# A weight load is issued ahead of the first row moves on the SyncE queue

**Profiler page.** One profiled execution on the slowest core, in us unless ns is written; L12 is line 12 of the kernel. 1 busy time (PEld: TensorE's weight loads), 2 busy tenths in 40 slices (PEclk: granted clock), 3 DMA queues, 4 the chain that ended last, 5 costly groups with the idle time before them and its releaser, 6 DMA issues.

```text
span 254.6 us, 6074 instructions; the slowest of 8 cores (249.1 to 254.6 us)
## 1 busy us (share of the span) xinstructions
PE 230.5 (91%) x2291; PEld 180.7 (71%) x2291; DVE 172.9 (68%) x477; ACT 98.8 (39%) x228; POOL 72.1 (28%) x120
## 2 busy tenths in 40 slices
PE   6699999989968796999999998989899899999994
PEld 2487589989745474678789654657776489999993
DVE  2579764254699972423787586877977458997776
ACT  2434652321355673586222355644533022122220
POOL 2849998300372000001110423583530100000000
PEclk9869999999999997699999999999999999999999
DMA  6599900000000074000000004684874003960000
GB/s 160 179 284 276 322 20 3 0 4 0 0 0 3 2 221 178 1 4 3 0 3 1 0 3 126 234 298 120 294 273 158 0 0 87 296 239 3 1 4 21
DMA packets 6877, 24.31 MB, mean 95 GB/s; under 512 B 1344, under 2 KB 1600, under 8 KB 6336
## 3 DMA queue, kind: packets, MB, share of 16 engines
q1 hardware_dynamic: 6560, 22.43, 27.4%
q10 hardware_dynamic: 288, 1.49, 2.1%
HBM read 23.70 MB, written 0.13 MB: 94 GB/s over the span
## 4 chain that ended last, share of the span: by engine, by line
PE 73%; DVE 12%; issue 6%; ACT 4%; POOL 2%; DMA 1%; POOLq 0%; ACTq 0%; DVEq 0%
PE psum L810 69%; DVE area L1587 5%; PE psum L829 2%; DMA X<-in_x_dram 1%; DVE area L1747 1%; DVE H L1879 1%; ACT area L727 1%; PE psum L963 1%; POOL area L2070 1%; POOL small_work L1916 1%; PE psum L1077 1%; ACT AT L496 1%; DVE area L1571 1%; ACT AT L490 1%; DVE small_work L1363 0%
## 5 line engine op out<-in xcount | busy, mean ns | idle before, releaser
L810 PE MATMUL psum<-area 128*64 128x65 f32 (+7 forms) x1264 | 96.4, 266 | 4.6 <-issue 2.5
L810 PEld LDWEIGHTS psum<-area 128*64 128x64 f32 (+5 forms) x1264 | 79.9, 140 | 19.8 <-issue 8.8
L1916 POOL TENSOR_TENSOR small_work<-small_work,pw 128x1 f32<-128x1 f32 (+1 forms) x16 | 9.2, 577 | 92.9 <-DVE small_work L1365 85.0
L1587 DVE TENSOR_REDUCE area<-psum 128x2 f32<-128x512 f32 x32 | 20.1, 674 | 6.8 <-PE psum L810 6.8
L810 PE MATMUL psum<-identb 128*128 128x512 bf16 x69 | 20.7, 422 | 3.8 <-POOL identb L2139 2.0
L786 ACT ACTIVATE area<-psum 128x128 f32<-128x128 f32 x34 | 9.4, 277 | 33.4 <-PE psum L810 32.3
L637 ACT ACTIVATE area<-psum 128x512 f32<-128x512 f32 x32 | 17.9, 597 | 8.8 <-PE psum L810 8.7
L810 PE MATMUL psum<-AT,w_mamba 128*128 128x128 f32 x128 | 15.7, 279 | 1.1 <-ACT AT L496 1.0
L1879 DVE SCALAR_TENSOR_TENSOR H<-psum,area,H 128x256 f32<-128x256 f32 x32 | 15.5, 484 | 1.3 <-DVE area L1873 0.2
L810 PEld LDWEIGHTS psum<-AT,w_mamba 128*128 128x128 f32 x128 | 14.8, 192 | 2.0 <-ACT AT L496 1.4
L1747 DVE TENSOR_REDUCE area<-psum 128x2 f32<-128x512 f32 x24 | 15.0, 682 | 1.7 <-PE psum L810 1.7
(11 more groups left out here) (283 smaller groups left out, 373.1 us busy)
## 6 DMA issues: line engine op xcount, KB each, us to landing
area<-in_experts_dram SPq DMA_DIRECT2D x31, 384.0 KB, 4.5
w_mamba<-in_mamba_dram SPq DMA_DIRECT2D x1, 2816.0 KB, 15.2
w_mamba<-in_mom_dram SPq DMA_DIRECT2D x1, 2440.0 KB, 12.5
w_fexp<-in_fexp_dram SPq DMA_DIRECT2D x1, 2056.0 KB, 21.8
w_w_in<-in_w_in_dram ACTq DMA_DIRECT2D x1, 1288.0 KB, 8.6
w_w_in<-in_experts_dram SPq DMA_DIRECT2D x3, 384.0 KB, 5.0
w_ctx<-in_ctx_dram SPq DMA_DIRECT2D x1, 512.0 KB, 5.0
w_rot<-in_rot_dram SPq DMA_DIRECT2D x1, 512.0 KB, 16.1
```

The lines of the kernel that those rows point to most:

```text
L810: return nc.tensor.matmul(out, lhsT, rhs, start=first, stop=last)
L1587: nc.vector.tensor_reduce(b.MX[:, i, h:h + 2], shaped(K.bank(("xs", i, g, p)), (2, T)), AX.X, ALU.max).then_inc(*K.step("vector", ("x_max" ...
L1916: nc.gpsimd.tensor_tensor(out, base, pw[:, 0:out.shape[-1]], ALU.pow).then_inc(*K.step("pool", name))
```

**Old kernel.**

| what | before |
|---|---|
| time, median of 3 runs | 255.65 us (254.65 to 256.16) |
| the profiled execution's own time | 256.38 us |
| its span, slowest core (core 2) | 254.6 us |
| spans of cores 0 to 7 | 252.5, 250.2, 254.6, 249.1, 250.7, 254.1, 249.7, 253.1 us |
| mean granted clock of cores 0 to 7 | 0.98, 0.986, 0.973, 0.993, 0.979, 0.973, 0.976, 0.966 |
| TensorE busy (core 2) | 230.5 us, 91% |
| VectorE busy (core 2) | 172.9 us, 68% |
| load of `mom`, issue to landing (core 2) | 12.5 us |

**Computes.**

```python
x = x + _L0_attn_ref(_layernorm(x), ...)    # state space mixer, then a gated MLP (gate, up, down)
x = x + _L0_xattn_ref(_layernorm(x), ctx, ...)  # rotary cross attention, 32 heads of 8
x = x + _L0_ffn_ref(_layernorm(x), ...)     # low rank experts
x = x + _L1_attn_ref(_layernorm(x), ...)    # mixture attention: 8 heads of 32, 6 memories
x = x + _L1_xattn_ref(_layernorm(x), ctx, ...)
x = x + _L1_ffn_ref(_layernorm(x), ...)     # mixture of 32 experts and 2 shared ones
```

**Modification.** The load of `mom`, with its wait for `("down", 1)`, moves ahead of the row moves of tile 0 in SyncE's program. Nothing else changes: the same DMAs, with the same waits, in another order.

```diff
-            maxima_rows(0)
-
             sp.wait_ge(*K.ready("tensor", ("down", NT - 1)))
             sp.dma_start(packs["mom"][:, 0:size_of["mom"]], io["mom"]).then_inc(loaded["mom"], 16)
+            maxima_rows(0)
             maxima_rows(1)
```

**Predicted.** The prediction took TensorE to bound the kernel from about 88 us on. With the slowest core gaining at least 1.5 us, and about 2.2 off 255.65 without other clock drops, it forecast 253.4 us, range 251.0 to 255.9.

**After the run.** Faster: a run takes 0.64% less time than it did.

| what | before | after |
|---|---|---|
| time, median of 20 runs | 255.55 us | 254.28 us |
| ratio to before, with its 95% interval | | 0.9936 (0.9915 to 0.9957) |
| the profiled execution's own time | 256.38 us | 254.57 us |
| its span, slowest core | 254.6 us (core 2) | 252.9 us (core 7) |
| spans of cores 2 and 5 | 254.6, 254.1 us | 249.5, 248.5 us |

The kernel is 0.6% faster. Medians here are over all runs and ratios are of the means of the fast runs alone: one run after, at 284.16 us with a low granted clock on four cores, is left out of the ratio.

What follows compares the result with a forecast made beforehand.

Steps and rivals of the forecast that it cites:

- The weights are not late: At mixture attention, which begins far behind the load's landing: an earlier landing is worth nothing by itself.
- TensorE's standstill of 2.49 us on one core and 0.29 us on another: Ahead of the same products on cores 2 and 3: an instruction fetch or small transfer held up by the load.
- About 5 us on core 2: Core 2's loss around the load: 2.2 us of standstill, then 2.0 and 1.0 us of lower granted clock.
- Cores 2 and 5 should fall to about 249.5 us: Both cores' spans, with the load moved away from the standstill, were to come to about 249.5 us.
- Nothing should be lost where the load goes: From about 64.6 to 77 us the kernel waits on VectorE without other DMA traffic, so the load costs nothing.
- Cores 7 and 0, at 253.1 and 252.5 us: These cores lose their time to lower clocks elsewhere, untouched by the change, and so limit the gain.
- The slowest core gains at least 1.5 us and about 2.2 in the likely case: Gain on the kernel's time: 1.5 us at least by this execution, about 2.2 where the other cores' clock drops don't come.
- The way to a slower time: Moved load delays a fetch on the maxima path, 2.5 us plus clock drop: about 257.5 us; 8% slower by over 0.5%.

**Why the prediction was right, and where its size was off.**

The cause first. The load of the mixture attention's weights held up a fetch of TensorE's instructions, which come in pieces of 16 KB. With the load issued at 88.6 us, the next 16 KB of TensorE's program came 14.9 to 17.8 us after the piece before it; with the load at 64 us they came 11.3 to 13.1 us after it. Before, TensorE stood still for 0.24 to 2.76 us on six of eight cores, at 96 to 100 us and ahead of the same products. With the whole load a second time at its old place all of the gain was gone (ratio to before 1.000). With TensorE's program 146 instructions longer at its start and the load left at its old place, the standstill at those products was gone and the ratio was 0.9934, a part of which the longer program brings by itself: with the change in, it went from 0.9936 to 0.9911.

**The weights are not late, so an earlier landing is worth nothing by itself.** Right. Before, they were first read at 132 us at the earliest, and had landed by 97.3 to 101.5 us. With the early copy there and the same load made again at the old place, the time was that of before.

**TensorE's standstill of 2.49 us on one core and 0.29 us on another comes from a held-up fetch of instructions or a small transfer.** The prediction left open which of the two; it is the fetch. The packet records show it late, and the products go on 1.2 to 1.6 us after it has ended, on six cores of the kernel before and on six of the kernel with the load made twice. A small transfer that belongs to these products is ruled out, since the longer program moved the standstill away from them. The Trainium skill, "Runtime: NRT & Kernel Launch", section "Instruction fetch mechanics", says that an engine's program comes in 16 KiB blocks of 256 instructions over a DMA queue of the sequencer's own, while the block before is run, and that a crossing is "mostly hidden". The trace agrees on the blocks (19 packets of 16 KB on one queue) and on the hiding where the DMA engines are free (no idle time at that border after the change); under a 2440 KB load it wasn't hidden, and TensorE stood still for up to 2.76 us.

**About 5 us on core 2: 2.2 of standstill, 3.0 of lower clock behind it.** Right in sum; the standstill was put at 2.2 us where its row shows 2.49. From the second tile's rotary query products at 68 us to the next products with rotary weights, that core took 42.47 us before and 37.14 us after, 5.3 us less. The granted clock, 0.50 for four us behind the standstill before, stays at 1.00. Of all standstills at this border, only the two longest, 2.49 and 2.76 us, had the clock fall behind them; behind one of 1.94 us in the kernel with the load made twice it stayed at 1.00.

**Cores 2 and 5 should fall to about 249.5 us.** They came to 249.5 and 248.5 us. That it was these two was chance of one execution: with the load made twice the longest standstills were on cores 1 and 4.

**Nothing should be lost where the load goes.** Right. Before, nothing was moved from 64 to 78 us. After, the load landed in 10.9 us, and from 60 to 135 us no core's TensorE stands still for over 0.15 us without a releaser that the trace shows.

**Cores 7 and 0, at 253.1 and 252.5 us, lose theirs to lower clocks elsewhere, which the change doesn't touch.** Only in part. Core 0 had a standstill of 0.49 us at the same products, the fetch was late on core 7 too, and both passed the stretch from 68 to 105 us in 37.03 to 37.05 us after, where they took 38.89 and 39.53 before. They did have a clock of 0.50 there before, core 0 for 3.4 us and core 7 for 6.8, from about 86 us; whether the load has a part in such drops is open, see below.

**The slowest core gains at least 1.5 us and about 2.2 in the likely case.** The mechanism held, the size was a little large: 255.55 us less 0.64% is 1.6 us, and the medians differ by 1.3. The term that was mis-sized is what comes on top of 1.5 us where the clock drops on other cores don't come. Something always comes: over the runs of the changed kernel the slowest core takes 252.3 us in the mean, 2.1 us over the mean core (250.2 us). The slowest one profiled, core 7 at 252.9 us, passed the same stretch in 37.03 us, as short as any, and lost its time elsewhere: in its chain stand 4.30 us for the input, where core 2 before has 3.57, a standstill of 0.81 us at 172 us, and 3.27 us for a row move at 185 us, the last two among the experts' loads. The profile before was also of a long execution: its mean core took 251.8 us, against 251.1 over 23 other runs. By those runs the change takes 0.9 us off the mean core and 1.2 us off the slowest (253.55 to 252.31 us), though the two kernels weren't run side by side there. So 5 us on single cores, and 2.0 us in the mean of eight over the stretch, are what one pair of executions shows; the kernel's time keeps 1.3 to 1.6.

**The way to a slower time, the load holding up another fetch in its new place.** It didn't come: on TensorE's queue fetches lie at 55 to 58 and at 78 to 80 us, with the load from 63 to 76 us between them, and the other queue of instruction packets, q14, has none from 56 to 106 us.

What stays open: with half of the load at the old place the time was 0.997 (0.9948 to 0.9993) of before, more than the one standstill of 0.57 us in its profile explains. Drops of the granted clock to 0.50 that begin at about 86 us, ahead of the load's packets, lasted 6.8 us instead of 3.4 on 6 of the 11 cores that had one in the four profiles with a load at 88 us, and on none of 3 in the two without. A short one costs about 1.0 us of the stretch and a long one 2.1 (38.0 and 39.2 us, on cores with no standstill, against 37.03). Whether the load has a part in their length wasn't tried.

**What to carry to other kernels.**

An idle time of TensorE that nothing releases, ahead of the same products on all cores and of different length on each, is to be held against the instruction queue in the trace: if a piece of the program comes late there, look for a large load in its way, and test it by moving the load or the borders. Put a large load where no engine is about to come to a border of its program, even if the data is needed only much later. And don't take what single cores gain in one profile for the gain of the kernel, whose time is the maximum over all cores: here 5 us on two cores of one execution went with 1.3 to 1.6 us.

**What the runs showed of the hardware.**

- A single 16 KB packet of instructions came 4.3 us later in the mean (16.3 against 12.0 us between two fetches) while a 2440 KB load of another queue ran, and then took about 1 us as elsewhere. It didn't wait for the load's end: on core 2 it started at 97.1 us, and the load landed at 101.1.
- A few instructions more at the start of a program moved its later borders: with 146 more a fetch came ahead of the load (at 84 to 87 us, the load at 87 to 89) instead of late behind its start, and the kernel became 0.66% faster (0.9934), as much as by the change itself, though part of that is its own start.
- The same standstill comes at other borders, among the experts' loads of 384 KB each: counting those over 0.3 us, 0.31 to 0.97 us on 6 of the 48 cores in the six profiles, at 172 to 188 us, and each time TensorE goes on 1.3 to 1.5 us after a fetch has ended. That these loads delay the fetch is argued from this likeness and wasn't tried. On core 7 of the changed kernel the fetch ended at 171.5 us:

```profile
170.74 1.39 PE L809 MATMUL psum<-area 128*64 128x65 f32 x40
172.94 0.45 PE L809 MATMUL psum<-area 128*64 128x65 f32 x8 [0.81 <-issue]
```
